# Query and key parts kept once in DRAM and replicated by the loads, with a new merged order, in a four-layer transformer kernel

## What was changed

Two things change. In `stack`, the queries' and keys' parts are stored once, as (part, row, token), each with one DMA. Before, every part was stored as often as the stack needs it, six rows of 512 tokens for each partition, in 3 DMAs (layer 1) or 6 (layer 2) for the queries and as many for the keys. The loads now do the replication: six DMAs of 16 partitions for the queries, where there was one of 96, and for the keys three DMAs of 48, 32 and 16 partitions in layer 1 (before: one) and twelve of 8 partitions in layer 2 (before: two). A block has 11 DMAs in layer 1 (before: 8) and 20 in layer 2 (before: 15). The loads now wait for both stores, and TensorE for all the loads of a block. The other thing is `MERGE`: the order in which the steps of the streams follow each other is another one nearly from its first letters to its last. The steps themselves are the same.

```diff
--- before.py
+++ after.py
@@ -25,30 +25,31 @@
 MERGE = (
-    "11al2a3l2cl2cl2clcl3c2lclcl2cl2cl2cl2cl2cl2cl3cl4c3lbcj3cbcbj2cbjbc2jb2c4j5c3j2cbjcjc2jbcb9c2jc3j5cb"
...
-    "2bkgbk2bcg2bkbabf2bcbkfkhcgk2hckck2hahafhafgi2h3c2ic2h2cg2ig2cicih3cicichi2chi2cichch3ci2ci2cici3c")
+    "12ala3cl2clc2lc3l3clcl2c2lcl2clcl4cl2cl3cl2clc2lclcb3cbcjc3j2c2bcbcbjcjcjcjcj2c4j3c3jcbcb6cb4c3jcjcj"
...
+    "ihihcichchci2ci2ci2ci6c")
@@ -290,9 +291,7 @@
         HV = {1: [arena[:, 7424 + 160 * k:7584 + 160 * k].rearrange("p (t g r) -> p t g r", t=4, g=8) for k in range(NBUF)],
               2: [res[:, 576 * k:576 * k + 576].rearrange("p (t g r) -> p t g r", t=4, g=16) for k in range(NBUF)]}
         HDR = {lay: {k: [nc.dram_tensor(f"scr{lay}{k}{b}", (3, r, T), BF16, kind="Internal").ap() for b in range(NB)]
-                     for k, r in (("m0", 16), ("m1", 16))} for lay in HB}
-        STACK = {lay: {k: [nc.dram_tensor(f"stack{lay}{k}{b}", (96 * 8, T), BF16, kind="Internal").ap() for b in range(NB)] for k in "qk"}
-                 for lay in HB}
+                     for k, r in (("q", P), ("k", P), ("m0", 16), ("m1", 16))} for lay in HB}
 
         def kof(lay, h):
             return h % 8 // 4 * 4 + h // 8 if lay == 1 else h
@@ -823,7 +822,7 @@
                     pe.wait_ge(*p_sba.at(3, 7))
                     pe.wait_ge(*xadd.at("wo", 3, 1))
                     pe.wait_ge(*s_exp.at(3, 7, 1))
-                pe.wait_ge(*stack_in[b].at(lay, "k", lay - 1))
+                pe.wait_ge(*stack_in[b].at(lay))
                 i, bank = b % NBUF, maxb(lay, b, n)(*u)
                 for h, t, o in tops_of(lay)[n]:
                     k = (t + 1) * P if CAUSAL[lay] else T
@@ -2005,21 +2004,12 @@
                 sy.dma_start(HK[lay][i][96:HR[lay], :, :], d[f"kone{lay}"].bitcast(BF16)).then_inc(*kone_in[i].up(lay))
 
             def stack(lay, b):
-                i = b % NBUF
-                qd, kd, qp, kp = STACK[lay]["q"][b], STACK[lay]["k"][b], qpart(lay, b), kpart(lay, b)
-                nj = lay
-                each = P // nj
-                todo = [(j, part, n, r) for j in range(nj) for part, n, r in ((0, 3, 0), (1, 2, 3), (2, 1, 5))]
+                i, dr, D = b % NBUF, HDR[lay], HD[lay]
                 sy.wait_ge(*part_done.at(lay, b, 0))
-                for j, part, n, r in todo:
-                    rows = qd.rearrange("(j m p) c -> j p m c", j=nj, p=each)[j]
-                    sy.dma_start(rows[:, r:r + n, :], qp[each * j:each * j + each, part:part + 1, :].to_broadcast([each, n, T])) \
-                        .then_inc(*part_q[b].up(lay, j, part))
+                sy.dma_start(dr["q"][b].rearrange("s r c -> r s c"), qpart(lay, b)).then_inc(*part_q[b].up(lay))
                 qpart.give((lay, b), part_q[b].now())
                 sy.wait_ge(*part_done.at(lay, b, 1))
-                for j, part, n, r in todo:
-                    rows = kd.rearrange("(j m p) c -> j p m c", j=nj, p=each)[j]
-                    sy.dma_start(rows[:, r:r + n, :], kp[each * j:each * j + each, 0:n, :]).then_inc(*part_k[b].up(lay, j, part))
+                sy.dma_start(dr["k"][b].rearrange("s r c -> r s c"), kpart(lay, b)).then_inc(*part_k[b].up(lay))
                 kpart.give((lay, b), part_k[b].now())
                 if b >= NBUF:
                     sy.wait_ge(*pv_mm.at(lay, b - NBUF, 31 if lay == 1 else 15))
@@ -2032,13 +2022,24 @@
                         sy.wait_ge(*pv_mm.at(1, 2 if i == 1 else 3, 31))
                     if i == 2:
                         sy.wait_ge(*bd_mm.at(1, NBLK - 1))
-                sy.wait_ge(*part_q[b].at(lay, nj - 1, 2))
-                sy.dma_start(HQ[lay][i][0:96], qd.rearrange("(r g) c -> r g c", g=8)).then_inc(*stack_in[b].up(lay, "q"))
-                sy.wait_ge(*part_k[b].at(lay, nj - 1, 2))
-                w = 96 // nj
-                for j in range(nj):
-                    sy.dma_start(HK[lay][i][w * j:w * j + w, 8 * j:8 * j + 8, :],
-                                 kd[8 * w * j:8 * w * j + 8 * w, :].rearrange("(r g) c -> r g c", g=8)).then_inc(*stack_in[b].up(lay, "k", j))
+                sy.wait_ge(*part_q[b].at(lay))
+                sy.wait_ge(*part_k[b].at(lay))
+                r0 = 0
+                for part, n in ((0, 3), (1, 2), (2, 1)):
+                    qs = dr["q"][b][part].rearrange("(r g) c -> r g c", g=8)
+                    for k in range(n):
+                        r = r0 + 16 * k
+                        sy.dma_start(HQ[lay][i][r:r + 16], qs).then_inc(*stack_in[b].up(lay))
+                    ks = dr["k"][b][0:n].rearrange("s (r g) c -> (s r) g c", g=8)
+                    if lay == 1:
+                        sy.dma_start(HK[lay][i][r0:r0 + 16 * n], ks).then_inc(*stack_in[b].up(lay))
+                    else:
+                        for k in range(n):
+                            for j in range(2):
+                                r = r0 + 16 * k + D * j
+                                sy.dma_start(HK[lay][i][r:r + D, 8 * j:8 * j + 8, :], ks[16 * k + D * j:16 * k + D * j + D]) \
+                                    .then_inc(*stack_in[b].up(lay))
+                    r0 += 16 * n
 
             def mxT(lay, b, hf):
                 i, dr, w = b % NBUF, HDR[lay][f"m{hf}"][b], 8 // halves_of(lay)
```

More of the change, by code:

```diff
@@ L48 @@
-    "ebdbea2ebkbeae2bekebebkbe2b2ekb2e2bebekebec2b2eke2becek2bkebebke2bekbebekbebebebk2e2bkbebebebae2beke"
-    "2beke2beke2beab2ebkeb2e2beke2b2ekebebebke2bekbebebekeb2e2b2e2beke2b2e2b2e2bekbebk2bk2bd2bk2bk2bckak2"
-    "ck2bak2bf2bckbfbf2bkfc2bg2bkbf2bagbkbgbckbgbk2bcbk2bfbg2babkbfbkg2bkcbfbf2bkbfbk2bgbfbk2bcbg2bgf2bkg"
-    "2bkgbk2bcg2bkbabf2bcbkfkhcgk2hckck2hahafhafgi2h3c2ic2h2cg2ig2cicih3cicichi2chi2cichch3ci2ci2cici3c")
+    "12ala3cl2clc2lc3l3clcl2c2lcl2clcl4cl2cl3cl2clc2lclcb3cbcjc3j2c2bcbcbjcjcjcjcj2c4j3c3jcbcb6cb4c3jcjcj"
@@ new lines @@
+    "3cb2cbc2jcj2cjbl3c5l3jcjb3jbcj2c2jl2jlbljl2j3lbljc3j2c2j2lj6l3cjcjb7c3bj3c4jc2j6cbjbj3c3j7c2bl3j3c2j"
+    "3cj3cjcbjbjljlc2jcjcb3j2cj5cb2lbjcjc2jcjcj6cj2b4j3c3j7cb3l2j2l2j2ljclclcl2cjljl2cl3c5lbc2bjcjcjbj3cl"
+    "jljcl3cb3j2cjcjlj2bl2jljbl2j2b2j2l2jbl2jclaljb4jljb2jajb2jal3jbjb2jlj2lj2l5jljl2jcbj2dbjd2bj3d2jdjbd"
+    "2jajbjajb2jb6j2b2jab3jbejejce2ja2ejb2e4jbjb2jcjbaje2jce3jc3jejejeajej2ej2eac2ea2ea2e2c2ed3c22ec2ec3e"
+    "d5ed2ede2be3bebkbebebebe2b2edek2becbebe2k2e2bd3bdbek2bec2ekc2e2bcebkbcebdbek2bdeckbdbebkbeb2e2bdbec2"
@@ new lines @@
+    "dk2bebk2bcbebckb2ebceckbebekb2ecbc2bk2bdecbk2bdbebkcbe2bebebkebe2c2bekcb2ekecbebe2bebeke2bcebke2bceb"
+    "ekbcebebce2cbecbedkebceke2bcece2bk2e2bkbebebke2bec2b3e2k2bcb2e2bke2bcbkbc2e2bcbcbebkebcbecbebkebkb2e"
+    "kc2b2ecbeb2ckecb2ce2cbcb2ekdebkecbcbckcbcb2cbekbcebekekebebkb2e2c2e2b3c2b2e2cecb2ke2bde2bcecbek2b2eb"
+    "ckb2e2bk2b2ed2bcbke2bcbkcecbebcecbke2bek2b2ek2b2e2bkbebe2bd2bckcecec2bcebeckebkc2bkdecbce2c2becbebec"
+    "kbebckbebckebebcecbce2bk2ebkec2bebebc2bkb2ekcbcbebce2bk2eke2c2bec2ebcb2cbeb2ecbkecbebec2bekbkcbdebek"
@@ new lines @@
+    "cbebc2bcbekb2ec2bk2b2ebk2bec2beck2ecb2c2e2cbebcecbcek2b2ekecbebcbecekb2e2ce2c2b2e2bkekcbeb2k2bc2bcbe"
+    "bekcedkc2ek2c2ecbe3cebebkebebcbcecbecbke2bk2ebcbebcebkec2bek2b2ebk2becebkbebcbkeb4cecebkbe2c2bc2ebke"
+    "be3cbcbebkece2bcek2bce2bc2e2bckebecbe2cebeckbekbcecekecbecebcbcbed3c2ek2be2bke4bk2be2bk3b2ek2bkebe3b"
+    "ebk2ebek3bk2beb3e3bekbk2e5bebkeb2kc6bk2bcbebebke3bkb2ebe2b2ea2k2bk3bc2bk4bkbcbkea2bkbcaebkbd2kbe2beb"
+    "kbk2b2d2bebabebekdbebkbekbebebab2ebk2bk2be2bek2bcbkbkbebdb2ebkbebe2bebke2bebabebkebebkb2ebke2bekebe2"
@@ new lines @@
+    "bekbe2bebebkebebeke2bab2eke2bed2b2ebkbeke2be2bebebebkebedbke2bekebeke2bebe2bebke2bebebebkebebebkb2ek"
+    "e2beke2bedbekbe2be2beked2bebebebkeke2beck2b2e3bebkebeck2eakbk3bebebkbeabekecke2bkbe2bebebdebkb2ekebe"
+    "dbebekbebkebebe2b2e2bek2e2bke2bedb2ebke2b2ebkebedbkb2ebk2e2beb2e2beae2bek2e2bea2ekebebkbedbebebkb2eb"
+    "ce2bek2beaebebkek2eced2bkbebekbebek2b2eke2bekebebd2b2ekbebebebke2bekb2ebkbebebekebebebe2b2e2bekebecb"
+    "eke2bke2bekbebe2b2ekebebce2bekeb2e2beae2bekebdebekb3e2bke2beaebebekb2ebce2bk2eke2bkebebke2beke2beke2"
@@ L54 @@
+    "bekebe2bebebebke2beke2b2ebkbebcbekbebkbebeabebebkbeb2e2bekebebkb2ebkebebebkebebe2b2e2bek2ekebebebebk"
+    "bebe2beke2bcbk2babdbkbcka2k2cabcbk2bgbk2bf2bcbkbc2bgf2bk2bfbgbkf2bfbc2b2k2bk2bf2bkf2baf2bkbfbkbfbgbg"
+    "bkbg2bk2bgba2bk2bk2bfk2bk2bgf2bkbgbg2bga2bg2khkfcg2hkfkcgfahchachacghihfci3cigh2c2i2chcicich2cichi2c"
+    "ihihcichchci2ci2ci2ci6c")
 class Semaphore:
```

## The computation

```python
# layer 1: 16 query heads, 4 key heads, rotary, causal
s = jnp.einsum('bhqd,bhkd->bhqk', q, k) * scale
s = jnp.where(mask, s, jnp.finfo(s.dtype).min)
p = jax.nn.softmax(s, axis=-1)
# layer 2: 16 heads, no mask
s = jnp.einsum('bhqd,bhkd->bhqk', q, k) / jnp.sqrt(HEAD_DIM)
y = jnp.einsum('bhqk,bhkd->bqhd', jax.nn.softmax(s, axis=-1), v)
```

## Baseline

| what | value |
|---|---|
| median of three runs | 1421.08 us (1420.46 to 1422.66) |
| profiled execution, its own time | 1419.12 us |
| span in the profile | 1417.3 us |
| granted TensorE clock, mean | 0.925 |
| TensorE (PE) busy | 1242.3 us, 88% |
| VectorE (DVE) busy | 899.0 us, 63% |
| ScalarE (ACT) busy | 696.2 us, 49% |
| GpSimd (POOL) busy | 323.3 us, 23% |
| DMA packets | 71420, 92.40 MB |
| SyncE's DMA queue, share of 16 engines | 20.8% |

### Profiler output for the unedited kernel

One profiled execution on the slowest core, in us unless ns is written; L12 is line 12 of the kernel. 1 busy time (PEld: TensorE's weight loads), 2 busy tenths in 40 slices (PEclk: granted clock), 3 DMA queues, 4 the chain that ended last, 5 costly groups with the idle time before them and its releaser, 6 DMA issues.

```text
span 1417.3 us, 23603 instructions
## 1 busy us (share of the span) xinstructions
PE 1242.3 (88%) x9139; PEld 729.1 (51%) x9158; DVE 899.0 (63%) x1859; ACT 696.2 (49%) x1680; POOL 323.3 (23%) x329
## 2 busy tenths in 40 slices
PE   7868679899888596599999999956999999999998
PEld 4535327767565464256666767722444333324665
DVE  4698434445566377457767777733678888784466
ACT  2463235777644430145654455423566556676621
POOL 1332520000233403622201032063232222101000
PEclk9988879999999795779999999977999999999999
DMA  8100212442001300232433336420142132101000
GB/s 239 33 1 1 75 45 63 118 134 61 21 16 33 90 4 23 89 94 78 132 116 95 104 105 191 126 56 25 23 96 68 29 70 65 28 0 30 1 8 23
DMA packets 71420, 92.40 MB, mean 65 GB/s; under 512 B 9823, under 2 KB 55647, under 8 KB 69695
## 3 DMA queue, kind: packets, MB, share of 16 engines
q1 hardware_dynamic: 67212, 82.50, 20.8%
q0 software_dynamic: 4096, 8.40, 2.0%
HBM read 62.10 MB, written 28.77 MB: 64 GB/s over the span
## 4 chain that ended last, share of the span: by engine, by line
PE 73%; DVE 11%; another core or an unknown queue 5%; ACT 5%; issue 4%; SPq 1%; DMA 0%; ACTq 0%; DVEq 0%
PE psB L427 36%; PE psA L427 31%; PE psB L431 4%; PE psA L431 2%; DVE mx L1457 2%; ACT pbuf L1790 2%; ACT pbuf L1704 1%; DVE st L1165 1%; DVE pbuf L1178 1%; SPq L1953 1%; DVE arena L1085 0%; DVE xT L1020 0%; DMA w<-in_outp 0%; DVE arena L1091 0%
## 5 line engine op out<-in xcount | busy, mean ns | idle before, releaser
L1790 ACT ACTIVATE pbuf<-psA 128x512 f32<-128x512 f32 (+3 forms) x768 | 351.0, 489 | 272.6 <-PE psA L427 232.4
L1457 DVE TENSOR_REDUCE mx<-psA 128x1 f32<-128x512 f32 (+3 forms) x520 | 325.3, 661 | 98.2 <-PE psA L427 70.0
L427 PE MATMUL psA<-arena 64*64 64x128 f32 (+7 forms) x1504 | 201.9, 298 | 34.2 <-issue 13.4
L427 PEld LDWEIGHTS psA<-arena 64*64 64x64 f32 (+3 forms) x1504 | 113.6, 137 | 114.9 <-issue 57.1
L1704 ACT ACTIVATE pbuf<-psA,st,rq 128x128 f32<-128x128 f32 x256 | 113.6, 459 | 102.5 <-DVE st L1168 96.8
L427 PE MATMUL psB<-pbuf,arena 128*64 128x128 f32 (+4 forms) x1536 | 135.1, 398 | 8.5 <-ACT pbuf L1716 5.1
L427 PE MATMUL psA<-arena,w 96*128 96x512 bf16 (+4 forms) x320 | 110.7, 394 | 1.8 <-DVE mx L1457 1.4
L427 PE MATMUL psA<-w_mdiagT,w_identb 128*128 128x128 bf16 x512 | 110.9, 224 | 0.0
L1165 DVE TENSOR_REDUCE st<-psA 128x4 f32<-128x512 f32 x64 | 44.0, 687 | 79.6 <-PE psA L427 45.4
L427 PE MATMUL psB<-xf,wA 128*128 128x128 f32 x624 | 89.5, 286 | 0.8 <-DVE xf L1323 0.7
L1846 POOL CAST arena<-tF 16x512 bf16<-16x512 f32 (+1 forms) x20 | 12.1, 606 | 315.5 <-DVE tF L1466 212.6
(11 more groups left out here) (317 smaller groups left out, 2234.0 us busy)
## 6 DMA issues: line engine op xcount, KB each, us to landing
wA<-in_moe SPq DMA_DIRECT2D x39, 576.0 KB
wA<-in_moe SPq DMA_DIRECT2D x39, 256.0 KB, 3.0
slots_x<-wA SPq DMA_DIRECT2D x20, 256.0 KB, 3.7
slots_y<-tH SPq DMA_DIRECT2D x18, 256.0 KB, 4.1
wA<-slots_x SPq DMA_DIRECT2D x15, 256.0 KB
arena<-stack1k SPq DMA_DIRECT2D x4, 768.0 KB, 7.1
arena<-stack2k SPq DMA_DIRECT2D x8, 384.0 KB, 7.1
stack1q<-arena SPq DMA_DIRECT2D x4, 384.0 KB, 3.9
```

Of the source, the lines that this page charges most:

```text
L427: return pe.matmul(out, lhsT, rhs, start=start, stop=stop, skip_group_check=True)
L1457: dv.tensor_reduce(m[:, t, h:h + c], maxb(lay, b, n)("mx", lay, b, n)[:, 0:c * k].rearrange("p (c k) -> p c k", c=c), AX.X, ALU.max) \
L1790: ac.activation(pb(lay, b, s, j)[:, 0:T - q0_], scoreb("ex", lay, b, s, j)[:, 0:T - q0_], ACT.Exp, bias=0.0, scale=1.0) \
```

## Forecast, written ahead of the run

The prediction took TensorE to bound the kernel, with 73% of the chain that ended last. Its sum was 1421 - 1 = 1420 us, with later stacks and the new order at 0 us; range 1404 to 1437 us.

## On the chip

Change in run time: +2.5%.

The changed kernel takes 1456.58 us (median; 1449.24 to 1460.73) against 1420.32 us for the kernel before beside it: a ratio of 1.0249, 95% interval 1.0226 to 1.0273. It is slower by 36 us, outside the predicted range.

The account below looks back on a forecast made before the run.

Parts of the forecast that it names:

- The stack comes 0 to 4 us later: Layer 2's stack loads: one store and 18 loads estimated at 14 to 18 us, against 13.5 us before.
- Off the path in seven of eight cases: 0 us: Stacks of layers 1 and 2 except the first: TensorE hardly waits there, so later stacks were to cost 0 us.
- the way to the slower side, 1435 us: New order puts first maxima right behind longer loads, or idles TensorE out of full clock: 1435 us; chance of slower 0.35.
- The new order is zero on average: Merged order of all engines' steps: TensorE's idle time can grow or shrink by some 10 us, taken as zero.
- Halved stores may give back 2 to 4 us at the first stack's stall: First stack, where TensorE stood 8.94 us: 2 to 4 us back if a fetch was held up by the burst.

## Looking back

### Why the prediction was wrong

The forecast was 1420 us, no change within its noise; measured were 1456.6 us against 1420.3 us. The main cause is the cutting of the stacks' loads (a stack is the replicated set of queries and keys of one block) into many loads of 16 and 8 neighbouring partitions. With layer 2's loads alone cut in that way in the kernel before (stores, bytes and order as they were) it took 1447.3 us against 1418.9 us, +2.1%, where the whole change brought +2.5%. TensorE then waited 20.6 us for the four stacks of layer 2 and was busy 15.0 us longer for the same matmuls (1257.3 us against 1242.3). About 12 us of these are an estimate of what the lower granted clock behind the waits cost: it had fallen to 0.50 in them and came back late.

- **"The stack comes 0 to 4 us later": the step that was mis-sized.** The prediction counted issue times (6.5 us for the 18 loads, a little under its lower bound of 7.2 us) and gave the last load about 3 us to land, as if a small load landed fast. The last one landed 11 us after it was issued. From the keys' store to the landing it took 21 us, where 14 to 18 were estimated and where it had been about 13: 8 us later. Two things slowed the loads. Loads of 8 partitions kept only half of the DMA engines busy, at a share of 0.43 to 0.56. Loads of 16 neighbouring partitions kept all of them busy but moved 135 GB/s; the kernel before, with loads of 96 and 48 partitions, had 211 GB/s at a share of 0.96 over its load phase. With the same number of loads but each spread over every sixth partition, the engines moved 200 GB/s at a share of 0.63, the waits fell to 6.5 us and the time to 1430.0 us (+0.7%).
- **What lies behind the two.** The Trainium skill, "DMA: Bandwidth & Descriptors", section "Why a DMA increments its semaphore by 16 and not by 1", states that a DMA is shared by the largest number of engines, up to 16, that divides the outermost sizes of both its access patterns, so 8 partitions get 8 engines. The trace agrees, with shares of 0.43 to 0.56. The Trainium skill, "SBUF — State Buffer", section "Door 1: The DMA port swizzle", states that DMA bandwidth depends on how many of the 16 ports a transfer's partitions reach, and that four neighbours share a port, so 16 neighbours reach 4. The 135 GB/s with neighbours and 200 GB/s with spread partitions agree in direction; that the ports are the reason was not shown, since the rows' addresses in DRAM moved with the partitions.
- **"Off the path in seven of eight cases: 0 us": wrong.** A fully busy TensorE was read as slack. It only says that the stack was in time, and not by how much. The first maxima of layer 2's block 0 started at 1042.7 us, and the loads had landed at about 1039.7: 3 us. With the loads alone cut, the load phase of this block grew from about 9.2 to 17.9 us, and 5.7 us of that became a wait. With the key loads alone cut, it grew by 4.4 us, and TensorE waited 1.3 us: +0.4% in all. So a delay of the size that was forecast would have cost little; one of twice that size did not fit into the slack.
- **The price of a wait was left out.** The changed kernel waits 20.2 us for stacks (15.7 in layer 2 and 4.5 in layer 1), is idle 26.3 us longer in all and busy 12.4 us longer. In the 12.3 us behind its longest wait TensorE was granted a mean clock of 0.76 where the kernel before had 1.00. The prediction named both losses as the way to the slower side, 1435 us, but put them down to the new order, and its sum had neither. The waits come in the old order too.
- **"The new order is zero on average": right within the noise.** With the old stores and loads in the new order the kernel took 1418.5 us against 1416.1 us, a ratio of 1.002 with an interval of 0.9995 to 1.0046. The new stores and loads in the old order gave +2.2%.
- **"Halved stores may give back 2 to 4 us at the first stack's stall": not shown.** With the new stores and loads in the old order this stall of TensorE was 7.4 us in place of 8.9; but with layer 1 left as before it was 4.6 us, so it varies by more than the gain. The prediction took the DMA engines as saturated there. They were busy at a share of 0.93 up to 470 us, and at 0.27 and 0.22 in the next 4 us, in which the stall went on. Its cause stays open.
- **Left open.** Layer 1's share: with layer 2 alone changed the loss was 1.6%, with both layers 2.2%, both in the old order, and the intervals overlap. The queries' loads were not cut alone.

### What to carry to other kernels

A load that was in time tells nothing of its slack: before a transfer is made longer, take the time from its landing to its first use, and subtract that once from the sum of all delays. Cost a transfer also by how many DMA engines it keeps busy and by how its rows lie, not by its bytes or its place in the queue alone: here one wide load with the copies already laid out in DRAM beat narrow loads, though the kernel with these moved less in all (86.11 MB against 92.40). To the waits of TensorE add what the rows show of the lower clock behind them, here an estimated 12 us beside 20.6 us of waits.

### What the hardware showed

- Loads of 16 neighbouring partitions with rows of 8 KB: all DMA engines busy at 135 GB/s, against 211 GB/s at a share of 0.96 for a phase with loads of 96 and 48 partitions. Loads of 8 neighbours: half of the engines busy at 69 to 90 GB/s.
- The same loads with the rows at a distance of six: 200 GB/s at a share of 0.63, no more than the queue handed out. A load of 8 partitions took SyncE's queue 0.65 us in place of 0.34 us.
- Around a wait of 5.7 us that ended at 1046.0 us the granted clock was 0.52 in the last 2 us of the wait, 0.50 in the 4 us of full work behind it, and 1.00 from 1052 us on.
